# Three PSUM banks a sequence in part C, and unread bf16 products at TensorE's planned idle times

### Which function is being tuned?

```python
h = _L0_tok_ref(x, ...)                                   # x: (16, 375, 128); time-delay layer, 371 rows out
h = h + _L0_attn_ref(_layernorm(h), Wq, Wk, Wv, Wo)       # 8 heads of 64, full attention, + its own input
h = h + _L0_ffn_ref(_layernorm(h), ...)                   # router: each row to one of 8 experts (128-512-128)
h = h + _L1_attn_ref(_layernorm(h), W_qkv, b_qkv, ...)    # 8 heads of 16, window of 64 keys
h = h + _L1_ffn_ref(_layernorm(h), ...)                   # causal attention, 2 heads of 64, then 8 gated experts
return h
```

### What does the change do?

In part C a slot now has three banks (0 to 2 and 3 to 5), and the buffers that were spread over four are laid over three; where a bank has a second use within a stage, a wait on its first use's readers is added or moved. The table of pieces is changed to match, so that the planned order may change too. `plan` now also returns, for each step of TensorE, how long TensorE stands idle before it in the plan, and `in_order` hands that on. From it `keep_busy` issues up to 8 matmuls of 128 x 128 by 384 columns in bf16, one for each 0.45 us of planned idle, whose result nobody reads. In part C they go to bank 6, before any step of TensorE and ahead of that step's waits; in part A they go to a bank of the slot that is free at the time, at seven places of a sequence.

```diff
+            where["p", t - 1] = len(pieces)
+            before = (len(pieces) - where["s", t - 1],) + ((len(pieces) - where["p", t - 2],) if t > 1 else ())
+            pieces.append((before, (("PE", 1.3),) + whole))
...
-    "bmax": [((1, 2, 3, 9), (("PE", .45), ("DVE", .56)))] + ring(4 * NT, 4, (("PE", .45), ("DVE", .56)), start=1)
+    "bmax": [((1, 2, 3, 9), (("PE", .45), ("DVE", .56)))] + ring(4 * NT, 3, (("PE", .45), ("DVE", .56)), start=1)
...
+        if e == "PE":
+            idle.append(when - free[e])
...
-    for r in order[engine]:
+    for n, r in enumerate(order[engine]):
+        if idle:
+            runs[r].idle = idle[n]
+        if fill:
+            fill(runs[r])
         next(going[r])
...
-        runs = runs_of(COUNT_A)
-        order = plan(ATTENTION0, B, len(slots))
+        runs = runs_of(COUNT_A, 4)
+        order, idle = plan(ATTENTION0, B, len(slots))
...
+                def keep_busy(z, b):
+
+                    for _ in range(min(int(z.idle / .45), 8)):
+                        mm(bank[:, z.b + b, 0:NQ * QT], identb[:], flat(mask["c_band_k"][:]), start=True, stop=True)
...
                 def norm(k):
                     def stage(z):
+                        if k == 0:
+                            pe.wait_ge(z.s["h_ready"], z.at("h_ready", 1))
+                        keep_busy(z, 1)
                         pe.wait_ge(z.s["hn_ready"], z.at("hn_ready", k + 1))
...
                 def qkv(z):
                     s = z.s
+                    keep_busy(z, 3)
...
                             if i == 0:
+                                keep_busy(z, 1)
...
+                    keep_busy(z, 1)
                     pe.wait_ge(s["parts_ready"], z.at("parts_ready", 2))
                     spread(EARLY)
...
                 def route(z):
                     s = z.s
+                    keep_busy(z, 3)
...
+                    keep_busy(z, 0)
                     pe.wait_ge(s["chosen"], z.at("chosen", 1))
...
-        runs = runs_of(COUNT_C)
-        order = plan(LAYER1, B, len(slots))
+        runs = runs_of(COUNT_C, 3)
+        order, idle = plan(LAYER1, B, len(slots))
...
+                def keep_busy(z):
+
+                    for _ in range(min(int(z.idle / .45), 8)):
+                        mm(bank[:, 6, 0:NQ * QT], identb[:], flat(mask["c_band_k"][:]), start=True, stop=True)
...
+                        if i == 3:
+                            pe.wait_ge(s["qk_hi"], z.at("qk_hi", 1))
+                            pe.wait_ge(s["qk_lo"], z.at("qk_lo", 1))
...
-                            if u >= 4:
-                                pe.wait_ge(s["max_done"], z.at("max_done", u - 3))
-                            to = bank[:, z.b + (u + 2) % 4, 0:2 * WIN]
+                            if u in (1, 2):
+                                pe.wait_ge(s["v_ready"], z.at("v_ready", u))
+                            if u >= 3:
+                                pe.wait_ge(s["max_done"], z.at("max_done", u - 2))
+                            to = bank[:, z.b + u % 3, 0:2 * WIN]
...
                             pe.wait_ge(s["exp_done"], z.at("exp_done", t))
+                            if t == 4:
+                                pe.wait_ge(s["o_norm"], z.at("o_norm", 1))
...
-                        pe.wait_ge(s["exp_done"], z.at("exp_done", MID["exp_done"] + NT * (hd + 1)))
+                        pe.wait_ge(s["exp_done"], z.at("exp_done", MID["exp_done"] + (2 * NT if hd else NT + 1)))
...
-                in_order("PE", stages, runs, LAYER1, order)
+                in_order("PE", stages, runs, LAYER1, order, idle, keep_busy)
```

More of the change, by code:

```diff
@@ L145, in attention1 @@
             whole = (("DVE", .8),) if t % 3 == 0 else ()
-            pieces.append(((len(pieces) - where["s", t - 1],), (("PE", 1.3),) + whole))
+            where["p", t - 1] = len(pieces)
+            before = (len(pieces) - where["s", t - 1],) + ((len(pieces) - where["p", t - 2],) if t > 1 else ())
+            pieces.append((before, (("PE", 1.3),) + whole))
     return pieces
@@ L165 @@
     "norm2": [((1,), (("DVE", 1.7), ("POOL", .6), ("DVE", 1.1))), TURN],
-    "bproj": [((2,), (("POOL", 3.0),))] + ring(4, 4, (("PE", .9), ("ACT", .49), ("DVE", .6)), 2) + [((1, 2, 3, 4), (("DVE", 2.9),)), ((4, 5), (("ACT", 3.1),))]
-    + [((6,), (("PE", 1.2), ("ACT", .85)))] * 2,
-    "bmax": [((1, 2, 3, 9), (("PE", .45), ("DVE", .56)))] + ring(4 * NT, 4, (("PE", .45), ("DVE", .56)), start=1)
+    "bproj": [((2,), (("POOL", 3.0),))] + ring(4, 3, (("PE", .9), ("ACT", .49), ("DVE", .6)), 2) + [((1, 2, 3, 4), (("DVE", 2.9),)), ((4, 5), (("ACT", 3.1),))]
+    + [((5,), (("PE", 1.2), ("ACT", .85)))] * 2,
+    "bmax": [((1, 2, 3, 9), (("PE", .45), ("DVE", .56)))] + ring(4 * NT, 3, (("PE", .45), ("DVE", .56)), start=1)
     + [((1, 2, 3, 4), (("PE", 1.7), ("DVE", 2.8)))],
@@ L174 @@
     + ring(2, 2, (("PE", .9), ("ACT", .97), ("SP", .05), ("DVE", 1.1))),
-    "cmax": [((1, 2), (("PE", .33), ("DVE", .43)))] + ring(H2 * NT, 4, (("PE", .33), ("DVE", .43)), start=1)
+    "cmax": [((1, 2), (("PE", .33), ("DVE", .43)))] + ring(H2 * NT, 3, (("PE", .33), ("DVE", .43)), start=1)
     + [((1, 2, 3), (("PE", .4), ("ACT", .8)))],
-    "cheads": ring(H2 * NT, 3, (("PE", .42), ("ACT", .38))) + [((4, 5, 6), (("PE", 1.6), ("DVE", .53))),
+    "cheads": ring(H2 * NT, 3, (("PE", .42), ("ACT", .38))) + [((3, 4, 5, 6), (("PE", 1.6), ("DVE", .53))),
                                                               ((2, 3, 4), (("PE", 1.6), ("DVE", .53)))],
@@ L194, in plan @@
                 program.setdefault(engine, []).append((k, i, us))
-    free = {e: 0.0 for e in program}
+    free, idle = {e: 0.0 for e in program}, []
     order = {e: [] for e in program}
@@ L239, in plan, with in_order @@
     assert len(ended) == count * len(pieces)
-    return order
-def in_order(engine, stages, runs, names, order):
+    return order, idle
+def in_order(engine, stages, runs, names, order, idle=None, fill=None):
     def through(run):
@@ L569, in tower, with runs_of @@
         M_ROW = 16
-        def runs_of(count):
+        def runs_of(count, banks):
             for z in slots:
-                z.count = count
+                z.count, z.b = count, banks * z.q
                 z.s = dict(zip([*count, "vector_step"][1:], z.signals))
@@ L792, in _ @@
                 stages = {"tdnn": tdnn, "norm0": norm(0), "qkv": qkv, "maxima": maxima, "heads": heads, "out0": out0, "norm1": norm(1), "route": route}
-                in_order("PE", stages, runs, ATTENTION0, order)
+                in_order("PE", stages, runs, ATTENTION0, order, idle)
             @block.scalar
@@ L1228, in bproj @@
                         g = i % G1
-                        mm(bank[:, z.b + i, 0:TP], bias["bqk1"][:, P * i:P * i + P], ones[:], start=True, stop=False)
-                        mm(bank[:, z.b + i, 0:TP], res["Wq1" if i < G1 else "Wk1"][:, g, :], x, start=False, stop=True)\
+                        if i == 3:
+                            pe.wait_ge(s["qk_hi"], z.at("qk_hi", 1))
+                            pe.wait_ge(s["qk_lo"], z.at("qk_lo", 1))
+                        mm(bank[:, z.b + i % 3, 0:TP], bias["bqk1"][:, P * i:P * i + P], ones[:], start=True, stop=False)
+                        mm(bank[:, z.b + i % 3, 0:TP], res["Wq1" if i < G1 else "Wk1"][:, g, :], x, start=False, stop=True)\
                             .then_inc(s["qk_psum"], 1)
@@ L1233, in bproj @@
                     for i in range(2):
-                        pe.wait_ge(s["qk_hi"], z.at("qk_hi", i + 1))
-                        pe.wait_ge(s["qk_lo"], z.at("qk_lo", i + 1))
+                        pe.wait_ge(s["qk_hi"], z.at("qk_hi", i + 2))
+                        pe.wait_ge(s["qk_lo"], z.at("qk_lo", i + 2))
                         for u in range(3):
                             t = 3 * i + u
-                            to = bank[:, z.b + i, tile(u)]
+                            to = bank[:, z.b + 1 + i, tile(u)]
                             mm(to, ones[:, 0:P], bias["bv1"][:], start=True, stop=False)
@@ L1252, in bmax @@
                             u = 4 * t + pair
-                            if u == 2:
-                                pe.wait_ge(s["v_ready"], z.at("v_ready", 2))
-                            if u >= 4:
-                                pe.wait_ge(s["max_done"], z.at("max_done", u - 3))
-                            to = bank[:, z.b + (u + 2) % 4, 0:2 * WIN]
+                            if u in (1, 2):
[3 more added lines that the diff above has]
+                            to = bank[:, z.b + u % 3, 0:2 * WIN]
                             mm(to, identb[:], mask["c_band_q"][:, t, :].unsqueeze(1).to_broadcast([P, 2, WIN]),
@@ L1261, in bmax @@
                                 g, j = divmod(2 * pair + a, J1)
-                                n = mm(bank[:, z.b + (u + 2) % 4, WIN * a:WIN * a + WIN], z.qz_hi[:, g, j, tile(t)],
+                                n = mm(bank[:, z.b + u % 3, WIN * a:WIN * a + WIN], z.qz_hi[:, g, j, tile(t)],
```

(40 more changed lines are left out.)

### Where does the old version spend its time?

One profiled execution on the slowest core, in us unless ns is written; L12 is line 12 of the kernel. 1 busy time (PEld: TensorE's weight loads), 2 busy tenths in 40 slices (PEclk: granted clock), 3 DMA queues, 4 the chain that ended last, 5 costly groups with the idle time before them and its releaser, 6 DMA issues. The chain is left out here.

```text
span 2712.3 us, 33637 instructions
## 1 busy us (share of the span) xinstructions
PE 2289.2 (84%) x12396; PEld 1440.9 (53%) x12396; DVE 1169.9 (43%) x2871; ACT 1109.4 (41%) x2321; POOL 350.5 (13%) x412
## 2 busy tenths in 40 slices
PE   2888888888888857948778878888786999999999
PEld 1444445445545435836556655566554566666665
DVE  4554555654555624534565455555552111111111
ACT  2545555445554432313333333333332444444443
POOL 2010000010000010031121112111200111111111
PEclk8888888888888878977787787787876999999999
DMA  4000000000010001120000000000000111111111
GB/s 151 14 24 18 21 24 21 18 21 21 21 25 17 15 7 54 56 80 10 9 15 10 13 9 11 14 13 9 10 12 21 68 36 50 57 57 57 40 46 35
DMA packets 62502, 82.11 MB, mean 30 GB/s; under 512 B 12334, under 2 KB 57062, under 8 KB 59782
## 3 DMA queue, kind: packets, MB, share of 16 engines
q1 hardware_dynamic: 57670, 65.47, 8.3%
q0 software_dynamic: 4672, 14.51, 1.7%
HBM read 50.16 MB, written 13.83 MB: 24 GB/s over the span
## 5 line engine op out<-in xcount | busy, mean ns | idle before, releaser
L1818 ACT ACTIVATE s_arena<-bank,s_m_b 128x371 f32<-128x371 f32 x512 | 254.9, 571 | 345.1 <-PE bank L1774 345.1
L1783 PE MATMUL bank<-s_arena,s_down 128*128 128x371 f32 x1024 | 340.7, 474 | 0.0
L1842 DVE TENSOR_TENSOR s_arena<-bank,s_arena 128x371 f32<-128x371 f32 x128 | 69.7, 545 | 532.3 <-PE bank L1783 532.3
L732 PE MATMUL bank<-s_arena,s_V 128*128 128x371 f32 (+1 forms) x768 | 267.6, 484 | 14.4 <-ACT s_arena L854 14.4
L1783 PEld LDWEIGHTS bank<-s_arena,s_down 128*128 128x128 f32 x1024 | 190.1, 190 | 102.4
L732 PEld LDWEIGHTS bank<-s_arena,s_V 128*128 128x128 f32 (+1 forms) x768 | 141.3, 192 | 99.6 <-issue 31.3
L930 DVE TENSOR_REDUCE s_Mx<-bank 128x2 f32<-128x742 f32 x192 | 171.6, 923 | 24.5 <-PE bank L701 22.5
L1772 PE MATMUL bank<-s_arena,s_up_hi 128*128 128x371 f16 x512 | 165.5, 323 | 7.5 <-DMA s_arena<-yT_lo_all 7.5
L701 PE MATMUL bank<-s_arena 64*128 64x371 f16 x384 | 123.4, 422 | 51.2 <-DVE s_Mx L930 48.2
L1774 PE MATMUL bank<-s_arena,s_up_lo 128*128 128x371 f16 x512 | 165.5, 323 | 0.0
L1773 PE MATMUL bank<-s_arena,s_up_hi 128*128 128x371 f16 x512 | 165.5, 323 | 0.0
(11 more groups left out here) (286 smaller groups left out, 4262.2 us busy)
## 6 DMA issues: line engine op xcount, KB each, us to landing
s_arena<-gateT_all SPq DMA_DIRECT2D x16, 1484.0 KB, 6.5
s_arena<-s_arena SPq DMA_DIRECT2D x160, 96.0 KB, 2.1
s_down<-in_m_W POOLq DMA_DIRECT2D x4, 2048.0 KB, 8.2
s_arena<-sorted_x SPq DMA_DIRECT2D x54, 64.0 KB, 1.8
sorted_y<-s_arena SPq DMA_DIRECT2D x54, 64.0 KB, 1.5
s_rows_in<-in_x SPq DMA_DIRECT2D x16, 187.5 KB, 2.4
s_h0T<-s_arena SPq DMA_DIRECT2D x128, 1.5 KB
out<-s_h_all SPq DMA_DIRECT2D x32, 64.0 KB
```

The lines of the kernel that those rows point to most:

```text
L732: n = mm(bank[:, z.b + 3, 0:T], z.V[0:ROWS[k], k, hd // 2, D0 * (hd % 2):D0 * (hd % 2) + 2 * D0], z.P[0:ROWS[k], hd % 2, k, :], start=k == ...
L1783: i = mm(bank[:, 4 + n % 2, 0:T], down[:, e, c, :], d.hid[:, c, :], start=c == 0, stop=c == FC - 1)
L1818: nc.scalar.activation(d.hid[:, c, :], hid_bank(n, c), ACT.Gelu_apprx_tanh, bias=res["m1_b1"][:, e, c:c + 1]).then_inc(s["gelu_done"], 1)
```

### How long did it take before?

| | before |
|---|---|
| time, median of 3 runs | 2733.73 us (2730.71 to 2734.18) |
| the profiled execution's own time | 2714.39 us |
| its span | 2712.3 us |
| TensorE matmul (PE), busy | 2289.2 us, 84% |
| VectorE (DVE), busy | 1169.9 us, 43% |
| ScalarE (ACT), busy | 1109.4 us, 41% |
| GpSimd (POOL), busy | 350.5 us, 13% |
| mean granted TensorE clock | 0.860 |

### Faster or slower?

The edit saved 3.0% of the run time.

| | before | after |
|---|---|---|
| time, median of 4 runs each | 2732.22 us (2730.36 to 2734.18) | 2648.30 us (2640.20 to 2663.45) |
| ratio | | 0.9699, 95% interval 0.9648 to 0.9751 |
| the profiled execution's own time | 2714.39 us | 2663.45 us |
| its mean granted TensorE clock | 0.860 | 0.893 |

The kernel is 3.0% faster, 84 us by the medians; the forecast was 2715 us with a range of 2665 to 2760. The profiled execution of before is a fast one and that of after the slowest of its four, so the two traces show only 51 us of it, and times are taken from the medians and ratios.

What follows compares the result with a forecast made beforehand. The prediction took TensorE as the fullest engine where the change acts, though none is full all the time. Its terms: 2734 - 35 - 5 + 18 + 5 = 2717, taken as 2715 us, range 2665 to 2760 us.

Steps and rivals of the forecast that it cites:

- the main mechanism: Parts C and A: unread products fill TensorE's planned idle time, so that its clock should fall less often.
- The gain of C's clock: Part C: fewer falls of TensorE's clock were to save 35 us, a quarter of some 140 us.
- The forecast's most: Part C: if all its work at the lower level took half the time, it would lose 17%, some 140 us.
- The discount to a quarter: Part C: 35 us expected, as the plan's idle is only roughly the real one and waits on VectorE stay.
- Three unread products a sequence as plain delay: Three products a sequence find no real idle, at up to 0.38 us each: 18 us lost over 16 sequences.
- The opposite case in the prediction: Clock gives only 30 us, eleven products a sequence are delay, 64 us: 2768 us; chance of slower by over 0.2%: 0.26.
- Three banks, put at 5 us of loss: Part C: a wait on the first half's normalising and shorter rings cost an estimated 0.3 us a sequence, 5 us.
- 5 us in part A: Part A: a gain of 5 us, with VectorE busy in the low stretch and products at seven places only.

### Why was the prediction right in its direction and wrong in its size?

The direction and the main mechanism held, and the time was outside the range: 2648 us against a forecast of 2715, with a lower bound of 2665. Two steps failed: what the unread products of part C would bring, net of their cost, and what the changed table of pieces would do to the order of the steps.

**The main cause: the unread products hold TensorE's clock up in part C.** With the three banks and the new order in place, the kernel took 2716.9 us without any unread products and 2649.0 us with those of C (0.9953 and 0.9718 of the kernel before, a difference of some 64 us). In the middle of C the granted clock rose from 0.84 to 0.94. When the same products were cut to 16 columns in place of 384, the clock stayed at 0.84 and the kernel took 2704.8 us. When they were given to the first eight of the sixteen sequences alone, the clock was 0.90 in a stretch of that half and 0.84 in one after it, where it is 0.93 with products throughout. The clock's records, laid over the products of the traces, say the same: TensorE worked at the lower level for 284 us of C with no unread products, 295 us with narrow ones and 150 us with wide ones. The Trainium skill's page "TensorE: Matmul & The Clock Gate", in "Part 1: The HAM clock gate", says that the throttled clock is the default and that activity releases it; the traces agree on the second, with 0.94 in place of 0.84, and no run here shows the first.

**The gain of C's clock, put at 35 us, a quarter of the most that it could give: mis-sized, and the first step that failed.** It measured some 64 us against no products and 56 us against narrow ones, with the cost of the products already taken off. The forecast's most was 140 us, from a C of 837 us in which TensorE is as busy at the lower level as at the higher. C took 898.5 us before, and TensorE worked for 332 us of it at the lower level, half of which is 166 us. The discount to a quarter was argued from the plan's idle being only roughly the real one; no row said a quarter. With the banks and order of the change, TensorE worked at the lower level for 284 us without products and for 150 us with them, and half of that difference, an estimated 67 us, is about what was measured.

**Three unread products a sequence as plain delay, 18 us: this term failed.** There are 23 a sequence, yet their cost is not to be seen. TensorE was busy for 708 us of C with 361 products more, and for 706 without them; its idle time fell from 172 to 121 us. Most of them lie where it would have stood idle, and the rest of the work is faster by about what they take. The price was too high as well: 0.38 us is the time from start to end of one such product, but in a row they start 0.16 us apart at the higher level and 0.32 at the lower, as the trace with products in C alone has them. With 16 columns, which did not move the clock, as many instructions made nothing slower that the times could tell (2704.8 against 2716.9 us without). The opposite case in the prediction, eleven products a sequence as delay and 2768 us, did not come; at its own price those are 67 us and not 64.

**Three banks, put at 5 us of loss: the step left out the order, and is the second that failed.** The prediction counted the extra wait and the shorter rings, at 0.3 us a sequence for which it had no row, but not that the changed table of pieces makes a new planned order. That order alone, on four banks and without unread products, took 2690.9 us, a ratio of 0.9882, some 32 us less than before. TensorE's idle time in C stayed (173 and 171 us), and its busy time fell from 725 to 698 us, as it worked at the lower level for 287 us in place of 332; of the query projection's products from 1400 to 1900 us, 90% of the time lay there before and 20% with the new order. The three banks took some 19 us of it back (0.9953 with them). That is more than the 5 us put down, but its size is uncertain, since the two intervals, 0.9842 to 0.9921 and 0.9899 to 1.0007, overlap. Which of its steps make the order better was not tried, and that it came out better was luck: nothing in the prediction looked for it.

**5 us in part A: as expected, but too small to tell.** A's last product starts at 1002.0 us before, at 997.5 us after, and at 1001.8 us with the products of A left out. The granted clock over all of A was 0.85 before and 0.86 after. The reason given for so little, that VectorE is busy in A's low stretches, rested on a single stretch of 5 us and was not tested.

In sum, of the kernel before: -32 us by the order, +19 by the banks, -64 by the products of C, -5 by those of A, together -82 us. The terms are steps between the measured ratios, so that they add up by construction; the intervals of the ratios reach 10 to 15 us to either side, and only the first and the third term are clear of that. By these sizes either miss alone would have left the prediction's sum inside its range: with 64 us for the products of C, their cost included, it comes to 2670 us, and with the order and banks as measured to 2699. Both together give 2652, below it.

### What carries over to other kernels?

Where TensorE's granted clock swings in a stretch that TensorE bounds, add up the time in which it works at the lower level, not the time that the clock is low: half of it is the most that a steady clock gives back, as the same product starts every 0.32 us there and every 0.16 us at the higher, and here the wide unread products gave back some 64 us of an estimated 142 (half of 284). Put them where the planned order has TensorE idle, into a bank that nothing else uses; 23 a sequence cost nothing here that could be seen. With 16 columns in place of 384 they left the clock where it was. And when a change rewrites a schedule's table, price the new order by itself before the reason for it, since here it moved the time by 32 us with no unread product in it.

### What did the runs show of the hardware that was not expected?

TensorE's clock fell with no long pause before it. From 1400 to 1900 us of the kernel before, TensorE was busy for 416 of 500 us and by the profile never stood idle for more than 1.94 us at a time, and the mean granted clock was 0.79.

The mean granted clock of a stretch hides part of what a low clock costs. Two orders of the same products had 0.78 and 0.79 over C and differed by 27 us in busy time. The stretch itself got shorter, so that the clock was low for 390 and 357 us; and of that, 58 and 69 us fell where no product ran.

The executions of one kernel spread by more than a term of the sum, and the clock goes with it: those of before lie between 2714 and 2735 us over all runs, those of three banks without products between 2695 (a mean granted clock of 0.867) and 2728 (0.854), and those of the kernel after between 2640 (0.903) and 2663 (0.893). The kernel with narrow products stayed within 3 us.
